# Ten of 25 taps of a depthwise convolution move from TensorE to GpSimd, in a fused convolution, attention and expert kernel

## The edit

For every image but the first, GpSimd computes taps 15 to 24 behind its routed values: one multiply of the shifted padded image by the tap's column of weights into a free buffer (the keys and values buffer KV), and one add into XLEPE, for each tap. TensorE keeps taps 0 to 14 and the identity, 32 groups for the two passes, and the stretches of groups in its order are shorter. ScalarE waits for the last tap before it overwrites the padded values, VectorE before it overwrites KV and before it adds the window attention. Image 0 keeps all 25 taps on TensorE.

```diff
-LEPE_BEFORE = {("dw", 0, 0): 12, ("dw", 1, 0): 8, "fc2": 10, ("centred", 0, 0): 6, ("var", 0, 0): 5, ("rstd", 0, 0): 6, "v": 5}
+POOL_TAPS = 10
+SHARED_GROUPS = [(a, tap) for a, tap in LEPE_GROUPS if not TAPS5 - POOL_TAPS <= tap < TAPS5]
+LEPE_BEFORE = {("dw", 0, 0): 6, ("dw", 1, 0): 6, "fc2": 6, ("centred", 0, 0): 5, ("var", 0, 0): 3, ("rstd", 0, 0): 3, "v": 3}
...
+        TAP = KV[:, 0].rearrange("p x c -> p (x c)")
...
             def stages_b_to_d(n, second, first):
-                groups = list(LEPE_GROUPS)
+                groups = list(SHARED_GROUPS)
...
             def a_values(m):
+                if not isinstance(m, int):
+                    act.wait_ge(lepe_done, POOL_TAPS * (m - 1))
...
                 def rows(t, p):
                     if t == 0 and p == 0 and not (isinstance(m, int) and m == 0):
                         dve.wait_ge(table_in, 16 * m)
+                        if not isinstance(m, int):
+                            dve.wait_ge(lepe_done, POOL_TAPS * (m - 1))
...
             def window_residual(m, t):
                 if t == 0:
                     dve.wait_ge(lepe_in, 16 * LEPE_DMAS * (m + 1))
+                    if not (isinstance(m, int) and m == 0):
+                        dve.wait_ge(lepe_done, POOL_TAPS * m)
...
+            def last_taps(m):
+                pool.wait_ge(lepe_in, 16 * LEPE_DMAS * (m + 1))
+                pool.wait_ge(v_ready, PX * (m + 1))
+                acc = XLEPE[:].rearrange("c (y x) -> c y x", y=SIDE)
+                product = TAP.rearrange("c (y x) -> c y x", y=SIDE)
+                for k in range(POOL_TAPS):
+                    tap = TAPS5 - POOL_TAPS + k
+                    dy, dx = divmod(tap, 5)
+                    done = POOL_TAPS * (m - 1) + k + 1
+                    fence(pool)
+                    pool.tensor_scalar(product, V_PAD[:, dy:dy + SIDE, dx:dx + SIDE], col("lepe_w", tap), 0.0,
+                                       ALU.mult, ALU.add).then_inc(tap_ready, 1)
+                    pool.wait_ge(tap_ready, done)
+                    pool.tensor_tensor(acc, acc, product, ALU.add).then_inc(lepe_done, 1)
+                    pool.wait_ge(lepe_done, done)
...
                 for t in range(WTILES):
                     values(m, t)
+                last_taps(m)
```

More of the change, by code:

```diff
@@ L304, in hybrid_layers @@
         pv_done, value_step, sums_ready = sem("pv_done"), sem("value_step"), sem("sums_ready")
+        tap_ready, lepe_done = sem("tap_ready"), sem("lepe_done")
         lepe_half_done, lepe_copied, lepe_in, x1_ready = sem("lepe_half_done"), sem("lepe_copied"), sem("lepe_in"), sem("x1_ready")
```

## What the kernel has to compute

```python
def _bra(x, ...):                     # windows of 2x2 pixels, 256 windows
    q  = xw @ wq.T * gq + bq
    kv = xw @ wkv.T * gkv + bkv
    v_img = ...                       # the values as an image, 128 channels of 32 x 32
    lepe = _dwconv(v_img.transpose(0, 3, 1, 2), w_lepe, b_lepe, 2)   # 5x5, padding 2
    _, r_idx = jax.lax.top_k(logit, TOPK)          # each window picks 4 windows
    attn = softmax(einsum(qh * SCALE, k_sel))
    out = einsum(attn, v_sel)
    return (out + lepe).transpose(0, 3, 1, 2)
x = x + _bra(x, ...)
h1 = relu(_dwconv(fc1(x), w_dw, b_dw, 1))          # 3x3 depthwise, 512 channels
x = x + fc2(h1)
t = to_tokens(x)                                   # 1024 tokens of 128
t = t + attention(layernorm(t))                    # 4 heads, softmax over 1024 keys
t = t + moe(layernorm(t))                          # 8 experts, top 2
```

## Baseline

| | before |
|---|---|
| median of 3 runs | 1983.28 us (1966.47 to 1987.16) |
| the profiled execution's own time | 1982.13 us |
| its span | 1980.3 us |
| TensorE, matmuls | 1751.7 us, 88% |
| VectorE | 1077.9 us, 54% |
| ScalarE | 927.2 us, 47% |
| GpSimd | 895.9 us, 45% |
| mean granted TensorE clock | 0.914 of full speed |

### Profiler output for the unedited kernel

The page is one execution under the profiler, slowest core; times in us unless marked ns, Lnnn a source line. Parts: engine busy times, 40 slices in busy tenths (PEclk is TensorE's granted clock), DMA queues, the critical chain, the costliest instruction groups (busy, mean ns, idle before and its releaser), DMA issues.

```text
span 1980.3 us, 53053 instructions
## 1 busy us (share of the span) xinstructions
PE 1751.7 (88%) x21824; PEld 1158.7 (59%) x21824; DVE 1077.9 (54%) x2437; ACT 927.2 (47%) x1289; POOL 895.9 (45%) x513
## 2 busy tenths in 40 slices
PE   2907999999989989899899999999898999998997
PEld 1503657665666657666566656666576666665565
DVE  3483566553765456552765537554565637540754
ACT  0001269323963159423783239632594328732872
POOL 2583991089503891069701794038910697000000
PEclk9556999989999989989998889899898989998998
DMA  3303000120003000040002100030000300000000
GB/s 115 119 11 128 3 12 2 54 89 13 2 2 119 24 12 2 1 141 3 12 2 94 48 13 2 2 119 24 12 2 1 129 9 5 2 11 2 1 1 12
DMA packets 32362, 67.05 MB, mean 34 GB/s; under 512 B 6240, under 2 KB 19552, under 8 KB 31968
## 3 DMA queue, kind: packets, MB, share of 16 engines
q0 software_dynamic: 9216, 33.56, 4.8%
q1 hardware_dynamic: 22880, 29.80, 4.7%
HBM read 46.56 MB, written 12.58 MB: 30 GB/s over the span
## 4 chain that ended last, share of the span: by engine, by line
PE 70%; DVE 10%; ACT 8%; issue 7%; POOL 2%; SPq 1%; DVEq 1%; another core or an unknown queue 0%; DMA 0%; ACTq 0%; POOLq 0%
PE psA L500 13%; PE psB L433 13%; PE psB L598 9%; PE psB L563 8%; PE psA L647 6%; PE psB L616 6%; DVE STACKED L1173 3%; PE psB L572 3%; ACT PT L813 3%; ACT P L805 3%; PE psB L582 2%; PE psA L448 2%; POOL PROD L1330 1%; PE psB L575 1%; PE psB L601 1%
## 5 line engine op out<-in xcount | busy, mean ns | idle before, releaser
L1124 DVE CUSTOM_DVE_ANT_0 P<-psB,W 128x1024 f32<-128x1024 f32 x256 | 313.6, 1225 | 146.8 <-PE psB L433 122.1
L1299 POOL DMA_INDIRECT KVSEL<-window_table,CHOSEN x64 | 60.4, 943 | 639.2 <-DMA window_table<-KV 622.2
L1312 POOL TENSOR_TENSOR KV<-KVSEL,Q 128x1024 f32<-128x1024 f32 x120 | 284.8, 2403 | 59.7 <-DVE S L996 32.6
L805 ACT ACTIVATE P<-P,NEGMAX 128x1024 f32<-128x1024 f32 x256 | 293.5, 1147 | 18.8 <-DVE NEGMAX L1132 17.4
L598 PE MATMUL psB<-W,P 128*128 128x128 f32 x2048 | 283.0, 281 | 18.3 <-ACT P L805 18.0
L1330 POOL TENSOR_TENSOR PROD<-PROD 128x1024 f32<-128x1024 f32 x180 | 272.7, 1515 | 14.1
L598 PEld LDWEIGHTS psB<-W,P 128*128 128x128 f32 x2048 | 226.8, 142 | 83.6 <-issue 55.7
L813 ACT ACTIVATE PT<-psB 128x1024 f32<-128x1024 f32 x256 | 261.3, 1021 | 12.9 <-PE psB L598 9.6
L433 PE MATMUL psB<-TN,W 128*128 128x512 f32 (+1 forms) x512 | 249.1, 621 | 14.8 <-DVEq L1176 11.8
L433 PE MATMUL psB<-STACKED 96*128 96x512 f32 x512 | 188.8, 450 | 17.9 <-DVEq L1177 17.7
L1244 DVE SCALAR_TENSOR_TENSOR PT<-psB,PT 128x128 f32<-128x128 f32 x512 | 138.2, 343 | 120.1 <-PE psB L616 97.7
(11 more groups left out here) (127 smaller groups left out, 2286.8 us busy)
## 6 DMA issues: line engine op xcount, KB each, us to landing
window_table<-KV SPq DMA_DIRECT2D x8, 1024.0 KB, 5.5
X<-x_by_window_dram SPq DMA_DIRECT2D x8, 512.0 KB
XLEPE<-x_dram SPq DMA_DIRECT2D x8, 512.0 KB, 3.8
XLEPE<-P SPq DMA_DIRECT2D x128, 32.0 KB, 1.8
out_dram<-PT SPq DMA_DIRECT2D x8, 512.0 KB, 3.7
W<-packed_dram SPq DMA_DIRECT2D x1, 3714.5 KB, 11.4
KVSEL<-window_table,CHOSEN POOLq DMA_INDIRECT x64
FC<-packed_dram SPq DMA_DIRECT2D x8, 64.0 KB, 2.3
```

Source lines behind the costliest of these rows:

```text
L805: act.activation(P[:, b, :], P[:, b, :], ACT.Exp, bias=NEGMAX[:, b, 1:2], accum_out=L[:, q, h:h + 1]).then_inc(p_ready, 1)
L1124: dve.tensor_tensor_reduce(P[:, b, :], ps[:], w("band", at, at + TOK), 1.0, -3.0e38, ALU.mult, ALU.max, NEGMAX[:, b, 0:1]).then_inc(free, 1)
L1312: pool.tensor_tensor(PRODUCTS[i % 2].rearrange("p (k c) -> p k c", c=C), KVSEL[:, t, keys, 0:C], Q[:, t, q, :].unsqueeze(1).broadcast_to([ ...
```

## A guess before measuring

The prediction took TensorE, busy 88% of the span, to bound the kernel: seven images at 9.9 us less each make 69 us less, 1914 us, with GpSimd's taps likely off the path; range 1885 to 1950 us.

## Timing with the edit

Run time went down by 3.9%.

| | before | after |
|---|---|---|
| median | 1982.18 us (10 runs) | 1904.88 us (1892.99 to 1918.11, 10 runs) |
| ratio, 95% interval | | 0.9613 (0.9574 to 0.9652) |
| the profiled execution's span | 1980.3 us | 1900.8 us |
| TensorE busy | 1751.7 us, 88% | 1673.4 us, 88% |
| VectorE, ScalarE busy | 1077.9, 927.2 us | 1083.3, 927.1 us |

The kernel became 77 us faster, and TensorE lost 78 us of work. GpSimd took on 247 us of it in another form. TensorE's share stayed at 88%: it still bounds the kernel.

The account below looks back on a forecast made before the run.

Parts of the forecast that it names:

- The cost of a group: TensorE's 5x5 taps: 16 matmul records each, 0.50 us a tap at the full clock, from 64 records in 1.98 us.
- The clock: First twelve taps cost 0.87 us each at granted clock 0.72; a slow stretch would otherwise fall on the neighbouring convolution.
- the lower price: Twenty tap groups fewer save 9.9 us an image at the full clock, not about 13 us at the mean cost.
- Little turns into waits: Three groups instead of six still cover the second reciprocal; only the step into the second projection may open tenths of a us.
- The sum: Whole kernel: seven images at 9.9 us each give 69 us less, 1914 us.
- GpSimd: Ten taps of multiply (1.3 to 2.5 us) and add (2.47 us): 40 to 52 us, ending at 790 to 802 us.
- The forecast way to a slower kernel: GpSimd over 7 us a tap, VectorE waiting past 820 us: about 2020 us; slower by over 1% had chance 0.07.

## Afterwards

### Why the prediction was right

The prediction was 1914 us in a range of 1885 to 1950, and 1904.9 us was measured.

A turn is one pass of the loop over the images; its front is the part from VectorE's hand-over of the image (the copy of XLEPE to XR) to the value projection, where all the taps stand.

**The main cause** of the gain is the work taken off TensorE: 20 of the 52 groups of small matmuls that compute the 5x5 taps, in seven turns. TensorE is busy 88% of the time before and after. With half of the taps moved the kernel took 1938.7 us, 2.2% less than before, with ten moved 3.9% less. With GpSimd doing its ten taps while TensorE kept all its groups, the ratio was 1.000.

**The cost of a group** was forecast at 0.50 us at the full clock, from a row of 64 records (four groups) in 1.98 us. Back to back it is 0.44 us. The row began at 664.25 us, and the next began 1.77 us later:

```profile
666.02 1.96 PE L500 MATMUL psA<-V_PAD,LEPE_DIAG 32*32 32x256 f32 x64
```

From 42 to 32 groups, too, the front of a turn fell by 4.4 us. A row's length includes the tail of its last matmuls, which overlaps the next row. By this step alone the sum would be 7 x 20 x 0.44 = 62 us, less than the 69 forecast.

**The clock** is the step that failed. The prediction took the lower price of a group, since a slow stretch would otherwise fall on the 3x3 convolution behind it. In an ordinary turn (2 to 6) it didn't: 13.5 us a turn were saved, where 9.9 were forecast. The first twelve groups were read at a granted clock of 0.72, but that was the mean over 24 us; they themselves ran at 0.51, and the 3x3 convolution behind them took 11.7 us before and after. In the third turn the six groups taken from ahead of it gave 5.8 us (9.82 to 4.03), not 2.6, and the three taken from beside the second reciprocal 2.5 us (5.29 to 2.74), not 1.3. Only in the first turn was the lower price right: from the first taps to the convolution's end six groups fewer saved 3.0 us. The granted clock in the third turn, before the change and then after, where the first taps and the convolution's start lie:

```profile
639.00:653.00 14.00, 13.90 (x258) 0.51 0.03 8
653.00:667.00 14.00, 14.00 (x350) 1.00 0.24 74
```

```profile
631.00:638.00 7.00, 7.00 (x145) 0.52 0.01 2
638.00:652.00 14.00, 14.00 (x338) 1.00 0.28 80
```

Half clock lasted 14 us with twelve groups there and 7 us with six. The time at half clock in a front, its length times twice what the mean granted clock lacks to 1, went from 20.7 to 11.0 us on average over turns 2 to 6. Half of the difference, 4.9 us, and 20 x 0.44 = 8.8 us of work make 13.7 us; 13.5 were measured (99.2 to 85.8).

Where the groups stand adds nothing that the kernel as a whole shows. With the same 32 groups placed so that twelve stood first, the front of an ordinary turn was 3 to 4 us longer, yet the kernel took 1907.6 us, against 1910.0 for the changed kernel on the same chip, since the rest of the turns and the first and the seventh front were shorter. So the removed groups and the clock that goes with them are worth some 80 us; what the choice of stretch adds isn't measurable.

**"Little turns into waits"** held in turns 2 to 6 and failed in the first and the seventh. The first gave 2.4 us of its front. GpSimd's key products end late there, VectorE's residual add stands behind their sums, and TensorE waited 1.8 us that the taps had covered. Then it ran at half clock until about 249 us: from fc2's end to the value projection the mean clock was 0.61 instead of 0.90, and this part grew by 4.4 us though it has eight groups fewer. The same 32 groups in other places show it: with none first the wait was 4.2 us and the front 95.4 us, with six first 1.8 and 94.6, with twelve first there was no wait, and the front was 89.6 us. The seventh turn gave 7.2 us: 1.3 us idle ahead of the 3x3 convolution were no longer covered, and the convolution took 11.2 us instead of 9.7.

**The sum** came out nearer than its parts, by luck. Turns 2 to 6 gave 67.3 us in all, 18 more than forecast for them, the first and the seventh together 10 less. With 2.5 us from outside the fronts that is 79.4 of the 79.5 us between the two spans, and 69 were forecast.

**GpSimd** cost a little less than forecast: 1.14 us for the multiply, forecast at 1.3 to 2.5, and 2.40 us for the add, forecast at 2.47. Ten taps took 38 us, forecast at 40 to 52. That they would end before their reader was right; by the forecast's own upper end (802 us against 797) they would not have. The Trainium skill says, on its page "GPSIMD Engine Reference", section "4.1 Engine selection", that one-input operations run at roughly line rate there and two-input ones about twice as slow as on VectorE. The multiply has one image as input, the add two, and their times agree with that order; no run here has either on VectorE. The forecast way to a slower kernel, VectorE waiting for the last tap, didn't occur: with the taps left out on GpSimd the kernel took 1908.1 us, the same. But the room was small. Over the seven turns the last tap ended 5.4 to 9.3 us ahead of its reader, closest in the first (342.9 against 348.3 us). By that count an eleventh tap of 3.8 us would still be hidden and a twelfth not; this was not tried. The distance also hangs on the placement: with twelve groups first it was 0.9 us in the first turn.

### What to carry to other kernels

When one engine bounds the kernel and another idles for a known stretch of each turn, work can move even where the idle engine is far slower at it: 247 us of GpSimd work bought 77 us. What decides is whether the receiver ends before its reader comes; read that distance turn by turn, the first turn too, because there an order that the filler used to hide can surface. Price removed matmuls by the step from one group's start to the next group's, not by a row's length, and at the clock that was granted where they stand, not at the mean of a longer slice. Judge a new placement over the whole kernel: here the fronts of five turns grew by 3 to 4 us, and the kernel's time stayed.

### What the runs showed of the hardware

After a pause of 1.8 to 2.5 us ahead of the first taps, the granted clock fell to half (1.2 of 2.4 GHz) within two microseconds of their start, in turns 2 to 6 of the kernels before and after the change. It stayed there 14 us with twelve groups of 32x32 matmuls behind the pause and 7 us with six (third turn), although TensorE was busy throughout. With no groups there, and the 3x3 convolution right behind a pause of 4.3 us, the convolution took 12.3 us. In the seventh turn of the kernel before no pause stood ahead of the twelve groups, and they took 5.48 us instead of the 9.2 to 10.4 us of turns 2 to 6. A second fall came with no pause ahead of it. In the third turn of the kernel before the clock was 1.00 until 696 us and 0.50 from 698 to 706 us, TensorE busy all the while; what ran as it fell were 16 matmul records with one column each (696.11 to 698.53 us).

In the first turn TensorE was slow beyond what the clock explains. While GpSimd's gather kept the DMA engines 94 to 95% busy, matmuls came at 3 to 8 records a us, in the kernel after:

```profile
184.00:188.00 4.00, 3.87 (x32) 0.93 0.95 355
188.00:192.00 4.00, 4.00 (x12) 0.50 0.94 331
```

The same convolution ran at 24 records a us at the full clock in the third turn. The kernel before shows it too (18 records from 188 to 194 us). What held TensorE up there is open; in the third turn the gather ran beside other matmuls.

Identical turns of one execution differed: in the changed kernel two fronts of equal work took 87.2 us at 0.92 and 84.0 us at 0.96. The Trainium skill says, on its page "TensorE: Matmul & The Clock Gate", section "What's actually happening", that the clock has only two levels and that how much runs cold varies from run to run with the phase of the chip's monitor. The trace agrees on the levels (slices of two us at 1.00 or 0.50, others only where it changes) and on the variation, which here came within a run too; what it hangs on no run here shows.

GpSimd's two passes over SBUF beside VectorE's score pass left that pass at 1225 ns. The Trainium skill's page "GPSIMD Engine Reference", section "8. Key points", says that it contends with VectorE's instructions that have two SBUF inputs or a two-port mode; the score pass reads PSUM, so this run doesn't test it.
